# Gated attention: one convolution part on ScalarE and GpSimd, output copies and key squares in another order; cross attention: the next batch's preparation placed otherwise

## What was changed

In gated attention the four taps of part 1 go from VectorE to ScalarE (four scaled copies out of the PSUM bank, the first into `cv`, three into the new `raw`) and GpSimd (three adds); ScalarE also makes the first tap of part 0. VectorE's other taps stand in another order around the output steps. The copy of the turned outputs is cut in two: `oT[:, 0]` on VectorE, `oT[:, 1]` on ScalarE; the output product goes by halves of the chunks. The scaling of `wo` goes from VectorE to GpSimd. The keys' squares stand between the SiLUs of k, v and q instead of in `attend`. The product `Wm` is made for one chunk at a time instead of two, and TensorE waits for each. In cross attention the units of the next batch are placed at calls n+2 to n+5 and n+7 instead of n+2 to n+4, and two transfers stand otherwise.

```diff
@@ gated_attention, gpsimd
+                def convolve(n):
+                    for lag in range(1, KW):
+                        pool.wait_ge(s_first, n * (KW + 1) + lag + 2)
+                        if lag > 1:
+                            pool.wait_ge(s_olag, n * (KW - 2) + lag - 1)
+                        pool.tensor_tensor(cv[:, 1, lag:], cv[:, 1, lag:], raw[:, lag - 1, 0:T - lag], ALU.add)\
+                            .then_inc(s_olag if lag < KW - 1 else s_other, 1)
+
+                def weigh(n):
+                    pool.wait_ge(s_D, n * 2 + PRIMED)
+                    pool.tensor_copy(Gn[:], G3[:, bass.ds(n, 1)].rearrange("p n t -> p (n t)")).then_inc(s_Gn, 1)
+                    pool.wait_ge(s_wo, n * 16 + 16)
+                    pool.wait_ge(s_x, n + PRIMED)
+                    pool.tensor_tensor(wos[:], wo[:], bc(normw[:].unsqueeze(2), [P, 2, D]), ALU.mult)\
+                        .then_inc(s_wos, 1)
...
+                convolve(0)
+                with pool.Fori(0, B * HKV - 1) as n:
+                    weigh(n)
+                    convolve(n + 1)
+                weigh(B * HKV - 1)
...
@@ gated_attention, tensor
-                    pe.wait_ge(s_conv, n * 4 + 4 + PRIMED)
+                    pe.wait_ge(s_conv, n * 3 + 3 + PRIMED)
+                    pe.wait_ge(s_first, n * (KW + 1) + KW + 1)
...
                         for cc in range(2):
-                            pe.wait_ge(s_Wm, n * 6 + 2 * r + cc + 1)
-                            if cc == 0:
-                                pe.wait_ge(s_Hb, n * 3 + 3)
-                                pe.wait_ge(s_Xs, n * 6 + 2 * r + 1)
-                            else:
-                                pe.wait_ge(s_Xs, n * 6 + 2 * r + 2)
                             for c in range(2 * cc, 2 * cc + 2):
+                                pe.wait_ge(s_Wm, n * 12 + 4 * r + c + 1)
+                                if r == 2 and c in (1, 2):
+                                    pe.wait_ge(s_Xs, n * 6 + 2 * r + c)
...
+                                    if c in (1, 2):
+                                        pe.wait_ge(s_Hb, n * 3 + 3)
+                                        pe.wait_ge(s_Xs, n * 6 + 2 * r + c)
...
-                    pe.wait_ge(s_oTc, n + 1)
                     pe.wait_ge(s_wos, n + 1 + PRIMED)
-                    for c in range(TT):
+                    for half in range(2):
                         for h in range(2):
-                            mm = pe.matmul(bank[:, 6 + c // 2, (c % 2) * D:(c % 2 + 1) * D], oT[:, h, c, :],
-                                           wos[:, h, :], start=h == 0, stop=h == 1)
+                            if half == 0:
+                                pe.wait_ge((s_oTc, s_oTa)[h], n + 1)
+                            for c in (half, half + 2):
+                                mm = pe.matmul(bank[:, 6 + c // 2, (c % 2) * D:(c % 2 + 1) * D], oT[:, h, c, :],
+                                               wos[:, h, :], start=h == 0, stop=h == 1)
@@ gated_attention, vector (convolve(n, lag, at) now makes one part of 2, 3, 0)
-                    dve.wait_ge(s_wo, n * 16 + 16)
-                    dve.tensor_scalar(wos[:], wo[:], normw[:], None, ALU.mult).then_inc(s_wos, 1)
...
-                            dve.tensor_tensor(Wm[:, cc], pair(cc), Dm[:, cc], ALU.mult).then_inc(s_Wm, 1)
+                            for c in range(2):
+                                dve.tensor_tensor(Wm[:, cc, :, c], pair(cc)[:, :, c], Dm[:, cc, :, c], ALU.mult)\
+                                   .then_inc(s_Wm, 1)
...
+                    if following:
+                        convolve(n + 1, 0, 0)
                     dve.wait_ge(s_sq, n + 1)
                     dve.reduce_sum(sso[:], sq[:].rearrange("p (a f) -> p a f", f=HK), axis=AX).then_inc(s_ss, 1)
                     if following:
-                        convolve(n + 1, 0, 0)
+                        convolve(n + 1, 0, 1)
...
                     if following:
                         convolve(n + 1, 1, 0)
-                        convolve(n + 1, 2, 0)
-                    dve.wait_ge(s_oT, n * 8 + 8)
-                    dve.tensor_copy(oT[:], bank[:, 4:6, :].rearrange("p h (c t) -> p h c t", c=TT))\
-                       .then_inc(s_oTc, 1)
+                        convolve(n + 1, 1, 1)
+                    dve.wait_ge(s_oT, n * 8 + 4)
+                    dve.tensor_copy(oT[:, 0], bank[:, 4, :].rearrange("p (c t) -> p c t", c=TT)).then_inc(s_oTc, 1)
                     if following:
-                        convolve(n + 1, 3, 0)
-                        convolve(n + 1, 0, 1)
-                        convolve(n + 1, 1, 1)
+                        for lag in range(2, KW):
+                            convolve(n + 1, lag, 0)
+                            convolve(n + 1, lag, 1)
                     dve.wait_ge(s_out, n + 1)
...
                     if following:
-                        convolve(n + 1, 2, 1)
-                        convolve(n + 1, 3, 1)
+                        for lag in range(1, KW):
+                            convolve(n + 1, lag, 2)
@@ gated_attention, scalar
+                def first(n):
+                    act.wait_ge(s_t, n * 32 + 32)
+                    for m in range(2):
+                        act.wait_ge(s_proj, n * 4 + 3 + m + PRIMED)
+                        act.activation(cv[:, m, :], bank[:, m, :], ACT.Identity,
+                                       scale=tap1[:, KW - 1:KW] if m else taps[:, 0, KW - 1:KW]).then_inc(s_first, 1)
+                    later(n, 1)
+
+                def later(n, lag):
+                    act.activation(raw[:, lag - 1, :], bank[:, 1, :], ACT.Identity,
+                                   scale=tap1[:, KW - 1 - lag:KW - lag]).then_inc(s_first, 1)
...
+                        if m == 0:
+                            act.wait_ge(s_kvt, n * 8 + 4)
+                            for c in range(TT):
+                                ins = act.activation(sq[:, c * HK:(c + 1) * HK], kps[:, c, 0:HK], ACT.Square,
+                                                     accum_out=ssk[:, c:c + 1])
+                            ins.then_inc(s_ssk, 1)
...
+                def turned(n):
+                    act.wait_ge(s_oT, n * 8 + 8)
+                    act.activation(oT[:, 1], bank[:, 5, :].rearrange("p (c t) -> p c t", c=TT), ACT.Copy)\
+                       .then_inc(s_oTa, 1)
...
                         out(n)
+                        following(n + 1)
+                        turned(n)
+                        later(n + 1, 2)
+                        later(n + 1, 3)
                         silus(n + 1)
@@ cross_attention
-            prep_at[n + 2] = prep.first_half(b)
-            prep_at[n + 3] = prep.values(b)
-            prep_at[n + 4] = prep.second_half(b)
+            for half in range(KD):
+                queries_keys, context = prep.halves(b)[half]
+                prep_at[n + 2 + 2 * half] = queries_keys
+                prep_at[n + 3 + 2 * half] = context
+            prep_at[n + 5] = prep_at[n + 5] + prep.values(b)[:prep.OWN_V]
+            prep_at[n + 7] = prep.values(b)[prep.OWN_V:]
```

More of the change, by code:

```diff
@@ L255, in gated_attention @@
         wsm = sb("wsm", [P, KD, SMALL])
-        taps = sb("taps", [P, 4, KW])
+        taps, tap1 = sb("taps", [P, 4, KW]), sb("tap1", [P, KW])
         rows = sb("rows", [P, 2 * HQ])
@@ L260, in gated_attention @@
         normw = sb("normw", [P, 1])
-        cv = sb("cv", [P, 4, T])
+        cv, raw = sb("cv", [P, 4, T]), sb("raw", [P, KW - 1, T])
         small = sb("small", [P, NT, SMALL])
@@ L309, in gated_attention @@
             sem(x) for x in ("KVw", "st", "H", "W", "Wm", "Y", "X", "Xs"))
-        s_O, s_o, s_sq, s_ss, s_ro, s_on, s_oT, s_oTc, s_out, s_x = (
-            sem(x) for x in ("O", "o", "sq", "ss", "ro", "on", "oT", "oTc", "out", "x"))
-        s_Hb, s_zero, s_lag = sem("Hb"), sem("zero"), sem("lag")
+        s_O, s_o, s_sq, s_ss, s_ro, s_on, s_oT, s_oTc, s_oTa, s_out, s_x = (
+            sem(x) for x in ("O", "o", "sq", "ss", "ro", "on", "oT", "oTc", "oTa", "out", "x"))
+        s_Hb, s_zero, s_lag, s_first = sem("Hb"), sem("zero"), [sem(f"lag{m}") for m in (2, 3, 0)], sem("first")
+        s_other, s_olag = sem("other"), sem("olag")
         c_gate, c_act_gate = sem("c_gate"), sem("c_act_gate")
@@ L341, in _ @@
                         sp.dma_start(w[:], d["ga_w"][j].rearrange("(h p) n -> p h n", p=P)).then_inc(s_w, 16)
-                        sp.wait_ge(s_conv, n * 4 + PRIMED)
+                        sp.wait_ge(s_conv, n * 3 + PRIMED)
                         sp.dma_start(taps[:], d["ga_taps"][j]).then_inc(s_t, 16)
+                        sp.wait_ge(s_other, n + PRIMED)
+                        sp.dma_start(tap1[:], d["ga_taps"][j, :, 1]).then_inc(s_t, 16)
                         sp.wait_ge(s_wos, n + PRIMED)
@@ L348, in _ @@
             def _(pool):
+                def convolve(n):
[12 more added lines that the diff above has]
```

(65 more changed lines are left out.)

## The program it belongs to

```python
# gated attention, 16 query heads in 4 groups of one key/value head (64 wide)
qkv  = concat(x @ Wq, x @ Wk, x @ Wv)                 # layer-normed x
conv = sum(pad(qkv)[:, i:i + T] * Wconv[:, i] for i in range(4))
q, k, v = split(silu(conv))
g = -exp(A_log) * softplus(x @ Wa + dt_bias); alpha = sigmoid(x @ Walpha); beta = sigmoid(x @ Wb)
v = v * beta;  k = k / (norm(k) + 1e-6);  q = q / 8
# over time: Hkk = e^g Hkk + k k^T;  Hkv = e^g Hkv + k v^T
#   xq = q;  twice: xq = q - 0.25 * xq Hkk;   o = xq Hkv
o = rmsnorm(o * alpha) * norm_w
y = o @ Wo

# cross attention, 16 heads of 16
y = softmax(causal(q k^T / 4)) v + softmax(qc kc^T / 4) vc   # own: 512 keys; context: 1601 keys
y = y @ Wp + bp
```

## The kernel as it stood

| | |
|---|---|
| measured | 3126.0 us, median of 3 (3123.67 to 3129.01) |
| profiled execution | 3127.0 us, span 3125.3 us, granted clock 0.914 |
| PE / DVE / ACT / POOL busy | 84% / 59% / 41% / 16% |
| output of first and last pass (L644) starts at | 112.3 / 853.8 us |
| stretch 308 to 505 us (gated), PE / DVE / ACT / POOL busy | 163.16 / 139.38 / 55.37 / 1.69 us |
| stretch 2150 to 2250 us (cross), PE / DVE / ACT / POOL busy | 98.39 / 82.35 / 74.39 / 15.29 us |

### Its profile

How to read it: one execution, slowest core, us unless ns; L and a number is a source line. 1 busy time by engine, 2 the same in 40 slices (tenths; PEclk the granted TensorE clock), 3 DMA queues, 4 the chain that set the end, 5 groups by cost and what they waited for, 6 DMA issues and landing times. The chain is left out here.

```text
span 3125.3 us, 40223 instructions
## 1 busy us (share of the span) xinstructions
PE 2613.7 (84%) x14766; PEld 1488.8 (48%) x14766; DVE 1854.4 (59%) x3633; ACT 1268.2 (41%) x2519; POOL 501.5 (16%) x272
## 2 busy tenths in 40 slices
PE   4788888887769749999369996799999999999778
PEld 3555555555546638888123333343343344343236
DVE  5766777767624521111557672677777867878375
ACT  1232323223213202222036673266666666767630
POOL 3000000000000042222263305323023014000000
PEclk8999999989969859999669998799999999999989
DMA  1000000000021246564132211621422412230000
GB/s 43 13 16 13 19 15 13 15 13 18 2 62 32 82 172 188 184 184 127 54 96 71 72 46 61 161 73 32 113 60 46 104 40 75 73 61 3 26 3 27
DMA packets 130851, 195.88 MB, mean 63 GB/s; under 512 B 15740, under 2 KB 109576, under 8 KB 124808
## 3 DMA queue, kind: packets, MB, share of 16 engines
q1 hardware_dynamic: 122536, 183.57, 20.5%
q0 software_dynamic: 8160, 10.26, 1.9%
HBM read 138.26 MB, written 55.53 MB: 62 GB/s over the span
## 5 line engine op out<-in xcount | busy, mean ns | idle before, releaser
L1783 DVE TENSOR_REDUCE xa_at_part<-xa_bank 128x1 f32<-128x400 f32 (+5 forms) x1280 | 641.1, 552 | 225.2 <-PE xa_bank L1712 131.6
L1875 ACT ACTIVATE xa_at_pr<-xa_bank 128x512 f32<-128x512 f32 (+4 forms) x1088 | 533.8, 561 | 216.7 <-PE xa_bank L1732 147.5
L1712 PE MATMUL xa_bank<-xa_con_k,xa_con_q 96*128 96x400 bf16 (+1 forms) x1024 | 288.7, 341 | 7.1 <-DMA xa_con_k<-con_k_parts 3.3
L1732 PE MATMUL xa_bank<-xa_con_q,xa_con_k 99*128 99x512 bf16 (+1 forms) x832 | 264.7, 383 | 15.6 <-ACT xa_at_pr L1875 15.5
L1749 PE MATMUL xa_bank<-xa_at_pr,xa_con_V 128*17 128x512 f32 (+1 forms) x1664 | 220.3, 601 | 0.1
L1712 PEld LDWEIGHTS xa_bank<-xa_con_k,xa_con_q 96*128 96x128 bf16 x1024 | 95.4, 98 | 249.8 <-issue 161.6
L1443 ACT ACTIVATE ex_hT<-ex_bank,ex_b 128x256 f32<-128x256 f32 x184 | 87.3, 474 | 295.9 <-PE ex_bank L1293 295.9
L1783 DVE TENSOR_REDUCE sa_at_part<-sa_bank 128x1 f32<-128x512 f32 x256 | 160.4, 683 | 54.7 <-PE sa_bank L1712 54.6
L1293 PE MATMUL ex_bank<-ex_xsT,ex_W 128*128 128x256 f32 x736 | 165.7, 384 | 0.9 <-DVE ex_xsT L1387 0.9
L1305 PE MATMUL ex_bank<-ex_W,ex_hT 128*128 128x256 f32 x736 | 162.7, 379 | 0.0
L1875 ACT ACTIVATE sa_at_pr<-sa_bank 128x512 f32<-128x512 f32 x256 | 136.3, 598 | 53.1 <-PE sa_bank L1732 52.4
(11 more groups left out here) (418 smaller groups left out, 4720.9 us busy)
## 6 DMA issues: line engine op xcount, KB each, us to landing
ex_W<-in_ex_w SPq DMA_DIRECT2D x46, 1024.0 KB, 7.1
con_k_parts<-xa_parts SPq DMA_DIRECT2D x24, 400.2 KB
xa_con_k<-con_k_parts SPq DMA_DIRECT2D x16, 600.4 KB, 8.1
ga_w<-in_ga_w SPq DMA_DIRECT2D x16, 448.0 KB
xa_con_k<-con_k_parts SPq DMA_DIRECT2D x16, 400.2 KB, 9.7
sa_q_parts<-sa_parts SPq DMA_DIRECT2D x48, 128.0 KB
sa_sa_q<-sa_q_parts SPq DMA_DIRECT2D x16, 384.0 KB, 3.9
own_q_parts<-xa_parts SPq DMA_DIRECT2D x48, 128.0 KB
```

Source lines behind the costliest of these rows:

```text
L1712: mm = pe.matmul(dst[:, 0:N], c.kind.q[c.u][0:Heads.ROWS, h, t * P:(t + 1) * P], c.kind.k[c.u][0:Heads.ROWS, h, at:at + N], start=True, st ...
L1732: mm = pe.matmul(dst[0:kn, 0:hi - lo], c.kind.k[c.u][0:Heads.FULL, 2 * pp + a, at:at + kn], c.kind.q[c.u][0:Heads.FULL, 2 * pp + a, lo:hi] ...
L1783: top = dve.reduce_max(self.part[i % 2][:, t, h, chunk:chunk + 1], self.side_bank(self.plan.index[unit])[:, 0:N], axis=AX)
L1875: act.activation(self.pr[0:kn, pair % self.PROBS, a, 0:hi - lo], self.bank[0:kn, one % self.SCORES, 0:hi - lo], ACT.Exp, scale=self.SCALE) ...
```

## On the chip

Run time went down by 2.7%.

The kernel after takes 3040.74 us (median of 4, 3039.63 to 3044.45) against 3125.32 us for the kernel before (median of 4): ratio 0.9725, interval 0.9711 to 0.974, 85 us less. The profiled executions differ by as much: spans of 3039.0 and 3125.3 us.

| stretch | before us | after us | difference |
|---|---|---|---|
| start to the first pass's output step (L644, now L664) | 112.3 | 117.7 | +5.3 |
| 15 distances from one pass's output step to the next | 741.4 | 667.2 | -74.2 |
| last output step to the context attention | 26.5 | 22.3 | -4.2 |
| context attention (not changed) | 184.3 | 179.7 | -4.6 |
| experts, self attention, feed-forward (not changed) | 1005.9 | 999.0 | -6.9 |

What follows compares the result with a forecast made beforehand. Gated attention was taken as bound by a chain across TensorE, VectorE and ScalarE, no engine full. 15 passages of 3.5 us (52), less 3 at the start, plus 1 to 5 in cross attention: 52 us less, 3074 us (3054 to 3100).

Steps and rivals of the forecast that it cites:

- The sum for a pass: Gated attention: 2.2 us between passes plus 1.3 us in the rounds, 3.5 us in each of 15 passages, 52 us.
- Between passes: Gated attention, TensorE's three waits for VectorE's queue between two passes: some 2.2 us a pass less.
- The earlier output product: Between passes: turned outputs copied as halves on two engines, no convolution in front; product ends about 1.5 us earlier.
- The convolution behind the sum into x: Between passes, VectorE: three multiply-adds left of four, as part 1 goes to ScalarE and GpSimd; 0.7 us less.
- the keys' squares only follow: Between passes: ScalarE's squares, ahead of the SiLUs, let the keys' norm come as much earlier; no gain of their own.
- In the rounds: Three rounds: halved weighting starts TensorE 0.5 us earlier, second half holds it in part; 0.4 us a round, 1.3 a pass.
- The start: Start of gated attention: GpSimd's first convolution stands ahead of its copy of the gates; 3 us lost.
- The cross attention: Cross attention: 1 to 5 us of removed stalls gained, while TensorE's work stays the same.
- The feared slowing of VectorE by GpSimd: Gated attention: GpSimd's adds stretch VectorE's multiply-adds on a shared path; 6 us a pass lost, 3165 us; slower given 0.04.

## Afterwards

### Why the prediction missed

Forecast were 3074 us (3054 to 3100), 52 us less; measured were 3040.74 us against 3125.32, 85 us less. The direction and the place were right, the size was not: the time lies below the range.

**Main cause.** The chain of a pass of the gated attention, which runs 16 times, became 4.07 us shorter where the clock costs nothing (48.26 to 44.19 us from one output step to the next), 61 us in 15 passes: the output product begins 1.59 us earlier, the keys' squares no longer stand between a table load and the keys' norm (0.97 us), and the three rounds take 1.48 us less. In the mean, with TensorE's clock falling less often, the pass became 4.95 us shorter (49.43 to 44.48), 74 us of the 86 us between the profiled executions. With only the products of the rounds put back to two chunks at a time the kernel lost 23 us of the gain, with only the keys' squares put back 19 us. No run put back the copy of the turned outputs or the order of VectorE's taps, so what begins the output product earlier is read from the timeline and not shown by a run. The three parts that were put back lengthened the pass by 1.49 us (rounds), 0.95 us (squares) and 0.75 us (part 1 on VectorE); if such parts add up, some 0.9 us are left for the copy and the order, an estimate.

**The sum for a pass, 3.5 us forecast, is the step that failed**, in two of its terms and by one that was left out.

- *Between passes: 2.2 us forecast, 2.58 us measured.* The earlier output product came as forecast (1.5 us forecast, 1.59 measured). The convolution behind the sum into x was said to give another 0.7 us; it gave 0.45 at the mask products (from 1.61 to 2.06 us), as three taps that wait for one another took 2.31 us there and the four of before, of two parts in turn, 2.84. The forecast took these as what ends last and let the keys' squares only follow. It is ScalarE's queue that ends last: SiLU of both halves of q, table load, squares, norm, decays, masks. The table load came 1.62 us earlier, and the squares, moved out from between it and the norm, gave another 0.97 us (2.83 us from load to norm before, 1.86 after). With the squares put back, the shortest pass was 45.1 us, 0.95 us longer. So the squares were a term of their own, about 14 us in all.
- *In the rounds: 1.3 us forecast, 1.48 us measured.* The mechanism held: TensorE waits 0.18 us where it waited 0.72, and the second half then holds it a little (eight products in 1.25 us instead of 1.08). The forecast took one wait for all three rounds; in the first TensorE had waited 1.34 us and now waits 0.57. VectorE took 2.48 us for four halved products where two whole ones took 2.35. With the products whole again a pass was 1.49 us longer.
- *TensorE's clock: not in the forecast, 0.88 us a pass, 13 us.* Before, TensorE made the output product at 1.2 GHz in 7 of 15 passes, behind a wait of about 2 us: it took 5.40 us there and 3.72 us at 2.4 GHz, and such passes took 50.1 to 51.0 us. Seven times 1.68 us are 12 of the 13 us. After, that wait is 0.44 us, the output product took 3.69 us in all 15 passes, and ten of them took 44.1 to 44.2 us. Where the kernel before only got products of constants in three of TensorE's waits, the clock in the passes rose from 0.93 to 0.99, the mean pass fell to 48.3 us and the kernel by 22 us, with no chain made shorter. The Trainium skill ("TensorE: Matmul & The Clock Gate", What's actually happening) says that the gate opens and closes by how busy the array has been of late; the trace agrees. The forecast could have read this: its rows came from one pass of 48.3 us, and the mean of 15 was 49.4.

Between the passes a gain was left. The last tap ended 2.1 us earlier and the table load came only 1.62 us earlier, as both SiLUs of q now follow that tap (1.15 us), where before one of them ran beside it. GpSimd has part 1 ready at 307.28 us, 3.6 us ahead of that tap's end; its SiLU placed first would fit into ScalarE's wait of 1.56 us. That is some 0.5 us a pass, an estimate from these rows that no run tried.

**The start: 3 us lost forecast, 5.3 us measured** (the first output step at 117.7 us instead of 112.3), but only half of that is the change's. GpSimd began to split the gates into bf16 parts 2.7 us later (at 72.08 us instead of 69.40), behind transposes and projections for which TensorE took 3.49 and 10.27 us instead of 2.19 and 8.86 (granted clock 0.76 from 30 to 66 us instead of 0.81); in the kernel before with only products of constants put into TensorE's waits, which has no convolution on GpSimd, it began at 72.16 us as well. From there to the first output step it is 42.93 us before and 45.58 us after. GpSimd splits the gates until 84.2 us, and only then adds part 1; ScalarE's second SiLU of q waits 8.03 us for it. The first line is of the kernel before, the others are of the one after:

```profile
69.40 4.07 POOL L360 TENSOR_TENSOR ga_Gr<-ga_Gs,ga_G 96x2048 f32<-96x2048 f32 x1 [37.96 <-ACT ga_Gs L713]
...
72.08 4.07 POOL L380 TENSOR_TENSOR ga_Gr<-ga_Gs,ga_G 96x2048 f32<-96x2048 f32 x1 [40.89 <-ACT ga_Gs L736]
...
84.25 3.73 POOL L357 TENSOR_TENSOR ga_cv<-ga_cv,ga_raw 128x511 f32<-128x511 f32 x3
...
88.00 0.63 ACT L763 ACTIVATE ga_X<-ga_cv 128x512 f32<-128x512 f32 x1 [8.03 <-POOL ga_cv L357]
```

With part 1 on VectorE the same stretch took 41.98 us. This offload therefore pays 0.75 us a pass and costs 3.6 us once; by times its net effect (ratio 0.973 without it, 0.9725 with it) can't be told from zero.

**The cross attention: 1 to 5 us forecast, 1.7 us in the traces**, and TensorE's busy time stayed (970.3 and 971.3 us). With its old placement under the new gated attention the ratio was 0.9728, against 0.9725 with the whole change, so it explains nothing of the miss.

**The feared slowing of VectorE by GpSimd did not come.** VectorE's multiply-adds took 740 ns in the median before and after, while GpSimd's adds took 1087 ns beside them. The Trainium skill ("SBUF — State Buffer", SBUF: two separate sides) has VectorE and GpSimd lock each other out only where VectorE is in a two-port mode or reads two SBUF operands against a GpSimd instruction that reads SBUF; of their two tiles these multiply-adds read one from PSUM, and the trace agrees (VectorE before and after, GpSimd after; ns least, median, most):

```profile
L549 DVE SCALAR_TENSOR_TENSOR ga_cv<-ga_bank,ga_taps,ga_cv x192: 726/740/751, 61.8 to 822.7; 128x511 f32<-128x511 f32 x48, 128x510 f32<-128x510 f32 x48, 128x509 f32<-128x509 f32 x48, 64x511 f32<-64x511 f32 x16
...
L574 DVE SCALAR_TENSOR_TENSOR ga_cv<-ga_bank,ga_taps,ga_cv x144: 725/740/750, 63.0 to 754.0; 128x511 f32<-128x511 f32 x32, 128x510 f32<-128x510 f32 x32, 128x509 f32<-128x509 f32 x32, 64x511 f32<-64x511 f32 x16
...
L357 POOL TENSOR_TENSOR ga_cv<-ga_cv,ga_raw x48: 1083/1087/1281, 84.2 to 750.2; 128x511 f32<-128x511 f32 x16, 128x510 f32<-128x510 f32 x16, 128x509 f32<-128x509 f32 x16
```

**What stays open.** The profiled gain of 86 us is 34 more than the forecast: the passes gave 22 of them, the stretch from the last output step to the context attention 4 (its output product took 4.54 us instead of 6.58), stages that the change does not touch 11.5, and the start and the cross attention together 4 less than forecast. Without those 11.5 us the kernel would have taken some 3052 us, just below the range. The context attention alone took 184.3 us before and 179.7 after, but 180.0 us with the kernel before and only the rounds changed, and 183.8 with the whole change but the old cross attention. So its length follows neither kernel; what decides it was not tried, and these 11.5 us are not shown to be the change's.

### What to carry to other kernels

In a chain over several engines, take the queue that ends last and list everything in it between two fixed points: an instruction there counts in full, however short (0.95 us a pass for four squares), while an instruction taken off another queue counts only as far as that queue reaches the chain. Compare several passes before adding up one: a mean above the shortest pass is a price of its own, here TensorE's clock, and shorter waits give that back too. Before moving work to an idle engine in a loop, look at what that engine still does at the start; and before charging a late start to the change, look whether the steps ahead of it were late too.

### What the runs showed of the hardware

- Filling TensorE's waits with products that nobody reads made the kernel faster, by 22 us in 3131 us, without any earlier result: the same 16 products took 3.72 us, where in 7 of 15 passes they had taken 5.40.
- A table load of ScalarE stood in the queue directly behind the activation before it (ended 312.09 us) and ahead of the logarithm (from 313.40 us): 1.31 us from one to the other, 1.28 of it the load. The Trainium skill ("ScalarE: Activation LUTs", What ACT_TABLE_LOAD costs) has about 1283 ns for the load, which agrees.
- GpSimd's add of 128 x 511 fp32 took 1.09 us, and VectorE's product of 128 x 512 out of PSUM 0.68 us.
